# A macaron-ALiBi-macaron block on eight cores: norms tile by tile at a stage's end, loads of the third stage issued in the second

## The diff under test

The layer norm becomes a class that works on one tile. At the end of the first macaron stage each tile's mean and variance are taken as soon as the tile is done, and all four are normalised before the barrier; in the ALiBi stage tiles 0 and 1 of the next norm are treated so, and tile 2 is left to the start of the second macaron stage. The second macaron stage's tiles, semaphores and loads are made ahead of the ALiBi stage, whose queue issues the loads and whose GpSimd makes the first rotary tables. The clearing of kT and v_half goes from VectorE to GpSimd. The bias of the ALiBi projection, before made into columns by 8 matmuls, is loaded as columns, which the host gathers. The function table of ScalarE is loaded at the start of the first macaron stage only.

```diff
+class LayerNorm:
+    def start(self, nc):                    # writes the constant -0.5
+        nc.vector.memset(self.mh[:], -0.5).then_inc(self.mh_ready, 1)
+    def moments(self, nc, dve, x, n):
+        nc.vector.bn_stats(self.stats[:, n, :], x[:, n, :]).then_inc(self.stats_ready, 1)
+        dve.wait_ge(self.stats_ready, n + 1)
+        nc.vector.bn_aggr(self.mv[:, n, :], self.stats[:, n, :]).then_inc(self.mv_ready, 1)
+        dve.wait_ge(self.mv_ready, n + 1)
+        nc.vector.tensor_scalar(self.ve[:, n:n + 1], self.mv[:, n, 1:2], EPS, None, ALU.add).then_inc(self.ve_ready, 1)
+    def apply(self, nc, dve, x, h, n):
+        dve.wait_ge(self.rstd_ready, n + 1)
+        nc.vector.tensor_scalar(h[:, n, :], x[:, n, :], self.mv[:, n, 0:1], self.rstd[:, n:n + 1], ALU.subtract,
+                                ALU.mult).then_inc(self.h_ready, 1)
+    def root(self, nc, pool, n):
...
+        pool.wait_ge(self.ve_ready, n + 1)
+        nc.gpsimd.tensor_tensor(self.rstd[:, n:n + 1], self.ve[:, n:n + 1], self.mh[:, n:n + 1],
+                                ALU.pow).then_inc(self.rstd_ready, 1)
+class MacaronLoads:                         # tiles, semaphores and DMA calls that were in macaron_phase
...
+    def load_layers(self, sp, w):
+        self.stage(sp, w, 0)
+        self.stage(sp, w, 1)
+        for l in range(max(self.slots_o, self.slots_f)):
+            if l < self.slots_o:
+                self.load_wo(sp, w, l)
+            if l < self.slots_f:
+                self.load_ffn(sp, w, l)
+    def first_tables(self, nc, pool):
+        pool.wait_ge(self.rotary_loaded, 48)
+        rotary_tables(nc.gpsimd, self.tabs, self.rotary, self.gain, 0, slice(0, 1)).then_inc(self.tabs_ready, 1)
+        pool.wait_ge(self.rotary_rest, 16)
+        rotary_tables(nc.gpsimd, self.tabs, self.rotary, self.gain, 0, slice(1, self.tiles)).then_inc(self.tabs_ready, 1)
...
 def macaron_phase(...)
@@ sync @@
-            table = w["rotary_all" if first else "rotary_window"]
-            ... rotary, gain, stage(0), stage(1), load_wo, load_ffn, in both macaron stages
+                loads.load_layers(sp, w)        # in the first macaron stage alone
+            sp.wait_ge(cleared, 1)
@@ gpsimd @@
-            layer_norm_pool(nc, pool, ln)
+            for n in range(T) if first else (T - 1,):
+                ln.root(nc, pool, n)
+            nc.gpsimd.memset(kT[:, :, :, 0:WIN], 0.0)
+            nc.gpsimd.memset(v_half[0:WIN, :, 0], 0.0).then_inc(cleared, 1)
...
+            if first:
+                loads.first_tables(nc, pool)
...
                 pads.spread(nc.gpsimd).then_inc(pads_ready, 1)
                 pool.wait_ge(pads_ready, 1)
+                for n in range(T):
+                    after.root(nc, pool, n)
@@ scalar @@
-            act.preload_act_table_set(EXP_AND_LN)
+            if first:
+                act.preload_act_table_set(EXP_AND_LN)
@@ vector @@
-            nc.vector.memset(kT[:, :, :, 0:WIN], 0.0)
-            nc.vector.memset(v_half[0:WIN, :, 0], 0.0)
...
-            layer_norm_vector(nc, dve, ln, x, h, lambda n: (x_loaded, 16) if first else (set_up, 1))
+            for n in range(T) if first else (T - 1,):
+                ln.moments(nc, dve, x, n)
+            for n in range(T) if first else (T - 1,):
+                ln.apply(nc, dve, x, h, n)
...
                         nc.vector.scalar_tensor_tensor(out=x[:, t, :], in0=h[:, t, :], scalar=0.5, in1=x[:, t, :],
                                                        op0=ALU.mult, op1=ALU.add).then_inc(x_done, 1)
+                        if after:
+                            dve.wait_ge(x_done, t + 1)
+                            after.moments(nc, dve, x, t)
+            if after:
+                for n in range(T):
+                    after.apply(nc, dve, x, h, n)
 def alibi_phase(...)
@@ sync @@
             sp.dma_start(dist[:], weights.w["dist"]).then_inc(dist_loaded, 16)
+            next_loads.load_rotary_first(sp, w, w["rotary_window"])
+            next_loads.load_rotary_rest(sp, w["rotary_window"])
+            next_loads.load_layers(sp, w)
@@ gpsimd @@
-            layer_norm_pool(nc, pool, ln)
...
+            next_loads.first_tables(nc, pool)
+            for n in range(WT - 1):
+                next_ln.root(nc, pool, n)
@@ vector @@
-            nc.vector.memset(one[:], 1.0).then_inc(one_ready, 1)
-            layer_norm_vector(nc, dve, ln, x, h, lambda n: (one_ready, 1))
-            dve.wait_ge(bt_ps, 1)
-            nc.vector.tensor_copy(bpad[:], M[:, 0:2 * GR].rearrange("p (n c) -> p n c", n=2))
-            nc.vector.tensor_tensor(bqs[:], M[:, 0:GR], qscale[:], ALU.mult).then_inc(bias_ready, 1)
...
                     nc.vector.tensor_tensor(xw[:, qt, :], xw[:, qt, :], M[:, 0:C], ALU.add).then_inc(x_done, 1)
+                    if qt < WT - 1:
+                        dve.wait_ge(x_done, qt + 1)
+                        next_ln.moments(nc, dve, xw, qt)
+                qt = tail(j, LAG_WP + 1)
+                if qt is not None and qt < WT - 1:
+                    next_ln.apply(nc, dve, xw, h, qt)
@@ tensor @@
-            pe.wait_ge(one_ready, 1)
-            for n in range(2):
-                for c in range(GR):
-                    last = nc.tensor.matmul(M[:, n * GR + c:n * GR + c + 1],
-                                            bwide[:, n, c, :, :, :].rearrange("p j r d -> p (j r d)"), one[:],
-                                            start=True, stop=True)
```

More of the change, by code:

```diff
@@ L276, in unit_heads @@
     return [4 * (u // 2) + u % 2, 4 * (u // 2) + u % 2 + 2]
[L279 to L305, removed]
@@ L308, in layer_norm_pool, with __init__ @@
[L308 to L313, removed]
+class LayerNorm:
+    def __init__(self, sb, sem, tiles):
+        self.tiles = tiles
+        self.stats, self.mv = sb("ln_stats", [P, tiles, 6]), sb("ln_mv", [P, tiles, 2])
+        self.ve, self.mh, self.rstd = [sb("ln_" + n, [P, tiles]) for n in ("ve", "mh", "rstd")]
+        self.mh_ready, self.stats_ready, self.mv_ready, self.ve_ready, self.rstd_ready, self.h_ready = [
+            sem("ln_" + n) for n in ("mh_ready", "stats_ready", "mv_ready", "ve_ready", "rstd_ready", "h_ready")]
+    def start(self, nc):
[11 more added lines that the diff above has]
+    def root(self, nc, pool, n):
+        if n == 0:
+            pool.wait_ge(self.mh_ready, 1)
+        pool.wait_ge(self.ve_ready, n + 1)
+        nc.gpsimd.tensor_tensor(self.rstd[:, n:n + 1], self.ve[:, n:n + 1], self.mh[:, n:n + 1],
+                                ALU.pow).then_inc(self.rstd_ready, 1)
@@ new lines, with __init__, stage, load_wo @@
+class MacaronLoads:
+    def __init__(self, sb, sem, tiles):
+        self.tiles = tiles
+        self.slots_o, self.slots_f = 2, 2 if tiles == TPS else 3
+        self.width = 3 * INNER // tiles
+        self.wstage = sb("wstage", [P, 2, self.width])
+        self.wo = sb("wo", [P, self.slots_o, PAIRS, C])
+        self.w1 = sb("w1", [P, self.slots_f, 2 * DI])
+        self.w2 = sb("w2", [P, self.slots_f, LF, C])
+        self.ln_g, self.ln_b = sb("ln_g", [P, self.slots_f]), sb("ln_b", [P, self.slots_f])
+        self.b1 = sb("b1", [P, self.slots_f, 2, LF])
+        self.b2 = sb("b2", [P, self.slots_f, C])
+        self.rotary = sb("rotary", [P, tiles, 4, DH])
+        self.gain = sb("gain", [P, 2, DEPTH, DH])
+        self.tabs = sb("tabs", [P, 2, tiles, 4, DH])
+        self.w_staged = [sem(f"w_staged{n}") for n in range(2)]
+        self.wo_loaded = [sem(f"wo_loaded{n}") for n in range(self.slots_o)]
+        self.wf_loaded = [sem(f"wf_loaded{n}") for n in range(self.slots_f)]
+        self.rotary_loaded, self.rotary_rest, self.tabs_ready = sem("rotary_loaded"), sem("rotary_rest"), sem("tabs_ready")
+    def stage(self, sp, w, n):
+        l, c = (n // self.tiles + 1) % DEPTH, n % self.tiles
+        sp.dma_start(self.wstage[:, n % 2, :],
+                     w["Wqkv"][l][:, c * self.width:(c + 1) * self.width]).then_inc(self.w_staged[n % 2], 16)
+    def load_wo(self, sp, w, l):
+        s = l % self.slots_o
+        sp.dma_start(self.wo[:, s, :, :], w["Wo"][l].rearrange("(k p) c -> p k c", p=P)).then_inc(self.wo_loaded[s], 16)
+    def load_ffn(self, sp, w, l):
+        s = l % self.slots_f
+        loaded = self.wf_loaded[s]
+        sp.dma_start(self.w1[:, s, :], w["W1"][l]).then_inc(loaded, 16)
+        for c, (r0, n) in enumerate(FCH):
+            sp.dma_start(self.w2[0:n, s, c, :], w["W2"][l, r0:r0 + n, :]).then_inc(loaded, 16)
+        for a in range(2):
+            for c, (r0, n) in enumerate(FCH):
+                sp.dma_start(self.b1[0:n, s, a, c:c + 1],
+                             w["b1"][l, a * DI + r0:a * DI + r0 + n].unsqueeze(1)).then_inc(loaded, 16)
+        sp.dma_start(self.b2[:, s, :], w["b2"][l].partition_broadcast(P)).then_inc(loaded, 16)
+        sp.dma_start(self.ln_g[:, s:s + 1], w["ln_g"][l].unsqueeze(1)).then_inc(loaded, 16)
+        sp.dma_start(self.ln_b[:, s:s + 1], w["ln_b"][l].unsqueeze(1)).then_inc(loaded, 16)
```

(114 more changed lines are left out.)

18 lines of the change are left out of this document (4 added, 14 removed).

## What the kernel has to compute

```python
# x is (4, 512, 128); everything in float32
x = x + 0.5 * ffn(layernorm(x))     # macaron stage 1
x = x + alibi(layernorm(x))         # ALiBi stage: 16 heads of 8
x = x + 0.5 * ffn(layernorm(x))     # macaron stage 2, same weights
def ffn(x):                         # DEPTH = 6 layers
    for i in range(6):
        x = attn_layer(shift_tokens(x), Wqkv[i], q_scale[i], k_scale[i], Wo[i]) + x   # 16 heads of 64, window 32
        x = ffn_layer(shift_tokens(x), ln_g[i], ln_b[i], W1[i], b1[i], W2[i], b2[i]) + x
    return x
```

## The kernel as it stood

| what | value |
|---|---|
| three timed runs | 1075.51, 983.02, 1061.9 us |
| profiled execution, its own time | 983.48 us |
| its span, slowest core (core 3) | 981.7 us |
| spans of the eight cores | 972.8 to 981.7 us |
| PE / DVE / ACT / POOL busy, share of the span | 91% / 88% / 83% / 64% |
| first macaron stage | 0 to about 498 us |
| ALiBi stage | 499 to about 582 us |
| second macaron stage | 583 to 982 us |

### Its profile

How to read it: one execution, slowest core, us unless ns; L and a number is a source line. 1 busy time by engine, 2 the same in 40 slices (tenths; PEclk the granted TensorE clock), 3 DMA queues, 4 the chain that set the end, 5 groups by cost and what they waited for, 6 DMA issues and landing times. The chain is left out here.

```text
span 981.7 us, 29037 instructions; the slowest of 8 cores (972.8 to 981.7 us)
## 1 busy us (share of the span) xinstructions
PE 888.8 (91%) x9821; PEld 703.4 (72%) x9821; DVE 865.8 (88%) x3361; ACT 819.5 (83%) x2553; POOL 623.9 (64%) x742
## 2 busy tenths in 40 slices
PE   1699999999999999999778956899999999999995
PEld 1478878878877887887645634677787778777874
DVE  4999999999999999999448857799999999999972
ACT  2589999999999999999736844589989998999983
POOL 3677777777777777776320006577777778776650
PEclk9899999999999999999967986799999999999996
DMA  8432133233234224112000006412434125221210
GB/s 198 99 93 51 50 93 95 51 93 95 51 91 97 51 81 107 50 51 68 10 17 1 2 17 175 109 51 55 111 93 101 51 64 141 55 55 37 58 31 6
DMA packets 52685, 68.87 MB, mean 70 GB/s; under 512 B 16829, under 2 KB 37178, under 8 KB 52538
## 3 DMA queue, kind: packets, MB, share of 16 engines
q1 hardware_dynamic: 52538, 67.01, 27.1%
HBM read 35.34 MB, written 0.20 MB: 36 GB/s over the span
## 5 line engine op out<-in xcount | busy, mean ns | idle before, releaser
L639 ACT ACTIVATE f_pr<-f_pr,f_mn 128x96 f32<-128x96 f32 x672 | 242.9, 366 | 1.7 <-DVE f_mn L744 0.6
L550 POOL TENSOR_TENSOR f_qk<-f_qk,f_swap 128x512 f32<-128x512 f32 x168 | 220.8, 1320 | 28.5 <-DVE f_swap L711 27.9
L560 POOL TENSOR_TENSOR f_pr<-f_pr,f_rden 128x384 f32<-128x384 f32 x168 | 138.7, 826 | 101.2 <-DVE f_rden L755 100.8
L744 DVE CUSTOM_DVE_ANT_0 f_pr<-f_psS,mask,f_norms 128x96 f32<-128x96 f32 x672 | 177.2, 308 | 9.3 <-PE f_psS L844 8.0
L824 PE MATMUL f_psQ<-w_high,f_xs_high 128*128 128x512 f32 x252 | 126.0, 500 | 31.2 <-DVE f_xs_low L690 14.8
L844 PE MATMUL f_psS<-f_kT,f_qT 64*64 64x96 f32 x2688 | 141.8, 256 | 1.9 <-DVE f_mn L744 1.8
L639 ACT ACTIVATION_READ_ACCUMULATOR f_pr<-f_pr,f_mn 128x1 f32 x672 | 128.8, 192 | 0.0
L844 PEld LDWEIGHTS f_psS<-f_kT,f_qT 64*64 64x64 f32 x2688 | 94.2, 132 | 46.8 <-issue 23.4
L711 DVE TENSOR_TENSOR f_swap<-f_psQ,f_tabs 128x256 f32<-128x256 f32 x336 | 124.5, 410 | 0.0
L865 PEld LDWEIGHTS f_psO<-f_prT,f_v_half 96*64 96x64 f32 x2688 | 91.1, 139 | 36.9 <-issue 25.6
L614 ACT ACTIVATE f_sq<-f_psQ 128x512 f32<-128x512 f32 x168 | 99.8, 594 | 21.2 <-PE f_psQ L824 16.0
(11 more groups left out here) (132 smaller groups left out, 1843.1 us busy)
## 6 DMA issues: line engine op xcount, KB each, us to landing
f_v_half<-f_v SPq DMA_DIRECT2D x42, 384.0 KB, 5.2
f_v_half<-f_v SPq DMA_DIRECT2D x42, 256.0 KB, 3.7
f_wstage<-in_L_ffn_Wqkv SPq DMA_DIRECT2D x24, 384.0 KB, 5.6
f_wstage<-in_L_ffn_Wqkv SPq DMA_DIRECT2D x15, 512.0 KB, 6.7
f_wo<-in_L_ffn_Wo SPq DMA_DIRECT2D x12, 512.0 KB, 5.7
f_w<-in_L_ffn_W SPq DMA_DIRECT2D x12, 341.0 KB
f_v_half<-f_v SPq DMA_DIRECT2D x30, 128.0 KB, 3.2
f_qk<-in_L_ffn_Wqkv SPq DMA_DIRECT2D x6, 256.0 KB, 8.8
```

What stands on the lines that cost most here:

```text
L550: nc.gpsimd.tensor_tensor(chunk, chunk, swap[:, k % 2, :], ALU.add).then_inc(rot_ready, 1)
L560: nc.gpsimd.tensor_tensor(group, group, rden[:, 4 * k:4 * k + 4].unsqueeze(2).broadcast_to([P, 4, KEYS]), ALU.mult).then_inc(p_ready, 1)
L639: last = nc.scalar.activation(pr[:, hd, :], pr[:, hd, :], ACT.Exp, scale=-1.0, bias=mn[:, hd:hd + 1], accum_out=row_sum[:, hd:hd + 1])
L744: last = nc.vector.tensor_tensor_reduce(pr[:, hd, :], S[k % 2][:, hh * KEYS:(hh + 1) * KEYS], const["mask"][:, int(t == 0), :], norms[:, t ...
```

## On the chip

Faster: a run takes 0.66% less time than it did.

The changed kernel took 978.4 us (median of 7 runs) against 984.59 us before. The ratio is 0.9934, 95% interval 0.9915 to 0.9953: faster, by 0.7%. The range of 961 to 979 us held the time, but the gain is 6.2 us where 13.7 were forecast. (Disturbed executions, like those of 1061.9 and 1075.51 us before and one of 1074.76 us after, are left out of all ratios.)

The account below looks back on a forecast made before the run. Macaron stages bound by TensorE, ALiBi stage by VectorE and ScalarE, with chains at two stage boundaries; 4.0 + 3.0 + 4.0 + 3.0 + 2.0 - 2.3 = 13.7 us off 983 gives 969 us, range 961 to 979.

Parts of the forecast that it names:

- Value move: Second macaron stage: the move of the values waits behind load issues, TensorE idles 4.04 us; with an empty queue that goes.
- clock behind it: Behind TensorE's idle time for the values: granted clock 0.80 over 19.8 us; without the gap, 3 us back.
- Waiting for the staged weights: Second macaron stage: VectorE waits for a staged piece of Wqkv; with the loads long landed, another 3.0 us won.
- First projections 4.0 us earlier: Second macaron stage's start: two memsets and tile 0's norm leave VectorE, tile 2's comes in; projections and squares about 4.0 us earlier.
- ALiBi stage's start: 3.57 us of bias matmuls before TensorE's transposes go, the last tile's norm ends before the barrier: net 2.0 us won.
- Two norms in the ALiBi stage: ALiBi stage: two tiles' norms come onto a nearly full VectorE, 2.3 us lost.
- The forecast's other side: Norms, tables and loads slow the ALiBi stage, the refilled pipeline falls into other waits: gain eaten up, 985 us.

## Looking back

### Why the gain came, and why it was half of what was forecast

**Main cause.** The kernel got faster because the second macaron stage's loads are issued during the ALiBi stage. (The first rotary tables, which are made from these loads, went with them in every run and are not told apart.) Before, SyncE's queue needed 29 us at the start of that stage to issue them, the move of the first tile's values stood behind them, TensorE idled 4.04 us for it on the slowest core (2.5 to 6.2 us on the eight) and its clock was granted at 0.80 in the 19.8 us after. With the loads and tables alone moved ahead, both norms and the clearing as before, the kernel took 973.89 us against 985.48 (ratio 0.9893). With all the rest of the change and the loads at their old place it took 988.03 us against 984.94 (1.0032, slower). The whole change gave 0.9934. So the rest of the change costs time in sum, and took back about 5 us of the 11.6.

**What failed.** 13.7 us were forecast, the stretches gave 6.1. Missing are some 3.9 us for a collision of GpSimd and VectorE that the forecast did not see, 2.2 us in the last layer of the first macaron stage, which it put at nothing, 1.6 us of a wait for weights that it read from one core, and 0.7 us in the ALiBi stage; other steps came out 0.1 to 0.4 us better than forecast.

Point by point, by what the prediction added up:

- *Value move, 4.0 us, and clock behind it, 3.0 us.* Right in mechanism, 5.3 us instead of 7.0 in the changed kernel. From the first rotation to the first value product it wins 3.0 us and from there to the end 2.3 us, with the granted clock at 1.00 behind the product where it was 0.80. With the loads alone moved the two stretches win 5.1 and 2.2 us, so these two terms were sized well, and the collision below took the difference. (The forecast called 0.80 over 19.8 us "some 4 us of half clock"; it is 7.9 us at half clock, which lose 4.)
- *Waiting for the staged weights, 3.0 us.* Right for core 3, the slowest, from which it was read, and mis-sized for the others. The way from the first xs_low to the first rotation was 3.0 to 7.8 us on the eight cores before (6.0 on core 3, 4.4 in the median) and 3.0 us on every core with the loads alone moved: 1.4 us in the median. One core's DMA wait stood for all.
- *First projections 4.0 us earlier, as the memsets and a norm leave VectorE.* This step failed. The squares behind the first projections came 6.1 us after the stage's start instead of 8.5: 2.4 us earlier, not 4.0. The first xs_low did start 4.4 us sooner, but the clearing had only gone to GpSimd and ran at the same moment as VectorE's normalising multiplication, which then took 2.46 us instead of 0.35. With the clearing held back on GpSimd until VectorE was past, the multiplication took 0.35 us, the squares came after 4.2 us, and the kernel took 973.63 us against 985.48, a ratio of 0.9889 where the whole change has 0.9934: the collision cost 1.95 us on the way to the first rotation and 1.9 us more behind it. The trace agrees here with the Trainium skill, page "SBUF — State Buffer", section "Who interferes with whom": GpSimd and VectorE's two-port modes, which tensor_scalar can take, exclude each other for a whole instruction. Here VectorE waited out two of them: GpSimd's second memset ended at 589.66 us, the multiplication at 589.75.
- *ALiBi stage's start, 2.0 us, as the 3.57 us of bias matmuls go and the last tile's norm moves ahead of the barrier.* Right in size, 2.1 us (6.6 to 4.5), not in the account of it. With the bias matmuls gone and the norm inside the stage the way was 6.6 us still. The matmuls had run beside the norm and ended 0.7 us ahead of it; the 2.1 us came only once the norm had moved too, and that move cost 2.2 us in the layer ahead.
- *Two norms in the ALiBi stage, 2.3 us lost.* Right in kind, too small: 3.0 us (72.0 to 75.0). With these norms back in the macaron stage, and the loads still beside it, the ALiBi stage took 71.9 us, so neither the loads nor the tables slow it. The forecast had no term for the clock: TensorE idled 2.21 us behind the second norm, where it had idled 1.42 us, and then ran at half clock for 3.4 us, which it had not done before; with the norm taken out again both were as before.
- *The last layer of the first macaron stage.* Missing from the sum, which took that stage as bound by TensorE. Up to the 22nd of the 24 tile-layers the median time moved by 0.2 us; in the last layer, where no further tiles follow, TensorE waits on VectorE and ScalarE. There the statistics of the next norm cost 2.2 us in the median (39.0 to 41.2); on every core the stretch got longer (at most 39.1 us before, at least 40.0 after). With them moved back into the ALiBi stage the stretch took 39.0 us again, and the kernel 975.96 us against 985.48.

The forecast's other side, a slowing of the ALiBi stage and a refilled pipeline that falls into other waits, did happen in part; it took half of the gain, not all. What stays open: with the second macaron stage's norm back in place the kernel took 972.22 us against 985.48, some 6 us better than the whole change. The stretches show 3.1 us less in the ALiBi stage, 1.8 us more at the next start, 0.6 us less up to the first rotation and 1.7 us less from there to the first value product, 3.6 us in sum over the medians of the cores, while the time is that of the slowest core. The 1.7 us go with a second stretch at half clock that is missing on half of the cores; what decides on it isn't isolated. Likewise the loads alone win 8.1 us by the medians and 11.6 us in the kernel's time: the cores' spans lay 9 us apart before (972.8 to 981.7) and 4 us apart then (969.0 to 972.9). The two fixes together (norms in their stages, clearing held back, loads ahead) were not tried.

### What to carry to other kernels

Move ahead what only occupies a queue that is idle there; work moved to an engine that is busy in the earlier stage, or in the last round of its pipeline, has to be priced in that round, not by the stage's average bound. Before a memset goes to GpSimd, look at which VectorE instruction will stand beside it. And read a wait for a DMA on all cores before its length goes into a sum. Of two chains that run side by side ahead of an instruction, taking away the one that ends first wins nothing.

### What the runs showed of the hardware

- A GpSimd memset of 0.74 us and the one of 1.79 us behind it stretched one VectorE tensor_scalar of 128x128 from 0.35 to 2.46 us, in the changed kernel and in its repetition alike. At the start of the ALiBi stage the same happens: the tensor_scalar on 128x384 took 1.46 us beside a memset of 1.33 us, and 0.40 us before, when it ran alone. In the run with the clearing held back, VectorE's rotation out of PSUM (0.69 us) ran beside the memset of v_half at its usual length.

```profile
502.41 1.33 POOL L1071 MEMSET al_v<- 128x1472 f32 x1 [1.47 <-POOLq L109]
...
502.48 1.46 DVE L1126 TENSOR_SCALAR xw<-x,al_pick 128x384 f32<-128x384 f32 x1
```

- Small delays cost TensorE twice: with 0.66 us of VectorE work added in a drained pipeline an idle time of TensorE grew from 0.31 to 1.10 us, and on five of eight cores 3.4 us at 1.2 GHz instead of 2.4 came within about 2 us of it. In the ALiBi stage an idle time that grew from 1.42 to 2.21 us was followed by the same on all eight. With the added work taken out again both kinds of dip were gone.
- A stage's fill at the lower clock is long: at the start of the second macaron stage 20.5 us at 1.2 GHz on five cores before (17.1 to 23.9 on the others), 17.1 and later 3.4 us on all eight after, and 13.7 us when the collision was gone.
